# Tokens grouped by expert: 15 pieces of 512 gathered rows in place of 4 blocks times 8 experts

### Which function is being tuned?

```python
x = x + attention(layernorm(x))            # 16 heads, softmax over allowed keys, output projection
z = layernorm(x)
probs = softmax(einsum('bsd,ed->bse', z, gate_w))
topk_probs, topk_idx = top_k(probs, 2)
oh = one_hot(topk_idx, 8)
h = gelu(einsum('bsd,fed,bske->bskf', z, w1, oh) + b1[topk_idx])   # w1: 512 x 8 x 128
y = einsum('bskf,def,bske->bskd', h, w2, oh) + b2[topk_idx]        # w2: 128 x 8 x 512
out = x + sum(y * topk_probs[..., None], axis=-2)
```

### Which lines change?

The expert stage is no longer dense. Each token's two experts give it two slots in a DRAM table that has room for 2048 rows of each expert (`x_sorted`); the normalised row of 128 values goes there by indirect stores from GpSimd, with its token number and gate values (528 bytes). A slot is the count of earlier tokens with the same expert, which a matmul with a triangle of ones gives (`rank`). When all four blocks have been placed, `plan` works out which expert and which 512 rows belong to each of 15 pieces, the most that 4096 rows in 8 groups can need. For each piece GpSimd gathers the rows and that expert's split weights (1 MB, now kept in DRAM by `store_weights` into `w_dram`), TensorE turns the rows, VectorE splits them, the two layers run as before, TensorE turns the result back, VectorE multiplies by the share and GpSimd scatters the rows to `y_dram`, 128 rows a transfer. Within a piece the next piece's rows are turned ahead of `first`, and the result of the one before last ahead of `second`. At the end the two results of each token are read back and added to x. The table is filled with zeros from ScalarE's queue early in the kernel.

```diff
+N_TILES = (TOPK * T + E * (QB - 1)) // QB
...
+        x_sorted = nc.dram_tensor("x_sorted", (XG_ROWS, ROW), F32).ap()
+        w_dram = nc.dram_tensor("w_dram", (E * P, 4 * F), F32).ap()
+        mid_dram = nc.dram_tensor("mid_dram", (T, D), F32).ap()
+        y_dram = nc.dram_tensor("y_dram", (TOPK * T, D), F32).ap()
...
+            sp.wait_ge(mid_stored, 16 * NB)
+            sp.wait_ge(xn2_ready, NB)
+            sp.dma_start(x_sb[:], mid_dram.rearrange("(p i) d -> p i d", i=NT)).then_inc(mid_back, 16)
+            sp.wait_ge(expert_done, N_TILES)
+            for b in range(2):
+                sp.wait_ge(y_sent[b], 16 * TB * ((N_TILES + 1 - b) // 2))
+            for c in range(NB):
+                for k in range(TOPK):
+                    sp.dma_start(y_back[:, k, TB * c:TB * c + TB, :],
+                                 y_dram[T * k:T * k + T, :].rearrange("(p i) d -> p i d", i=NT)[:, TB * c:TB * c + TB, :]
+                                 ).then_inc(y_in[c], 16)
+            for c in range(NB):
+                sp.wait_ge(out_ready, c + 1)
+                sp.dma_start(out.rearrange("a (p i) d -> p (a i) d", i=NT)[:, TB * c:TB * c + TB, :],
+                             x_sb[:, TB * c:TB * c + TB, :]).then_inc(out_stored, 16)
             sp.wait_ge(out_stored, 16 * NB)
...
+            def send_rows(j):
+
+                pool.wait_ge(slots_ready, j + 1)
+                for k in range(TOPK):
+                    for i in range(TB):
+                        nc.gpsimd.indirect_dma_start(x_sorted, bass.IndirectOffsetOnAxis(slots[:, j, k, i:i + 1].bitcast(U32), 0),
+                                                     xn[:, j % 2, i, :], None).then_inc(rows_sent[j], 16)
+
+            def store_weights(e):
+
+                if e >= 2:
+                    pool.wait_ge(w_stored[e % 2], 16 * (e // 2))
                 for layer, w in enumerate((w1T[:, e], w2T[:, e].rearrange("p f d -> p (f d)"))):
-                    hi, lo = (w_parts[:, E - 1 - e, layer, r] for r in range(2))
+                    hi, lo = (w_split2[:, e % 2, layer, r] for r in range(2))
                     nc.gpsimd.tensor_copy(hi, w).then_inc(w_rounded, 1)
                     pool.wait_ge(w_rounded, 2 * e + layer + 1)
                     nc.gpsimd.tensor_tensor(lo, w, hi.bitcast(F32), ALU.subtract).then_inc(w_split, 1)
+                pool.wait_ge(w_split, 2 * e + 2)
+                nc.gpsimd.dma_start(w_dram[P * e:P * e + P, :], w_out[:, e % 2, :]).then_inc(w_stored[e % 2], 16)
+
+            pool.wait_ge(sorted_zeroed, 16)
+            send_rows(0)
+            send_rows(1)
+            pool.wait_ge(wt_read, EARLY_W)
+            pool.wait_ge(misc_read, MISC_USE["expert_weights", W_GROUPS - 1])
+            pool.wait_ge(q_ready, NB)
+            for e in range(E):
+                store_weights(e)
+                if e == 3:
+                    send_rows(2)
+            send_rows(3)
+
+            def load_parts(t):
+                if t >= W_BUFS:
+                    pool.wait_ge(expert_done, t - W_BUFS + 1)
+                nc.gpsimd.indirect_dma_start(w_parts[:, t % W_BUFS].rearrange("p l r f -> p (l r f)"), None, w_dram,
+                                             bass.IndirectOffsetOnAxis(w_index[:, t:t + 1].bitcast(U32), 0)
+                                             ).then_inc(parts_in[t % W_BUFS], 16)
+
+            def load_rows(t):
+                if t >= 2:
+                    pool.wait_ge(x_split, t - 1)
+                nc.gpsimd.indirect_dma_start(x_rows[:, t % 2, :], None, x_sorted.rearrange("(r k) c -> r (k c)", k=TB),
+                                             bass.IndirectOffsetOnAxis(x_index[:, t:t + 1].bitcast(U32), 0)
+                                             ).then_inc(rows_in[t % 2], 16)
+
+            def send_y(t):
+                pool.wait_ge(y_gated, t + 1)
+                for i in range(TB):
+                    nc.gpsimd.indirect_dma_start(y_dram, bass.IndirectOffsetOnAxis(goes_to[:, t, i:i + 1].bitcast(U32), 0),
+                                                 y_rows[:, t % 2, i, :], None, bounds_check=TOPK * T - 1,
+                                                 oob_is_err=False).then_inc(y_sent[t % 2], 16)
+
+            pool.wait_ge(w_stored[0], 16 * E // 2)
+            pool.wait_ge(w_stored[1], 16 * E // 2)
+            pool.wait_ge(plan_w, 1)
+            load_parts(0)
+            for b in range(NB):
+                pool.wait_ge(rows_sent[b], 16 * TOPK * TB)
+            pool.wait_ge(plan_x, 1)
+            load_rows(0)
+            load_parts(1)
+            load_rows(1)
+            for m in range(N_TILES + 2):
+                if m + 2 < N_TILES:
+                    load_rows(m + 2)
+                    load_parts(m + 2)
+                if 0 <= m - 2 < N_TILES:
+                    send_y(m - 2)
...
+            nc.scalar.dma_start(x_sorted.rearrange("(p a) c -> p (a c)", p=P).rearrange("p (a c) -> p a c", c=TB * ROW),
+                                zeros[:].rearrange("p (a c) -> p a c", a=1).to_broadcast([P, XG_ROWS // P // TB, TB * ROW])
+                                ).then_inc(sorted_zeroed, 16)
...
+            act.wait_ge(plan_b1, 1)
+            for m in range(N_TILES + 2):
+                if m >= 2:
+                    act.wait_ge(expert_done, m - 1)
+                    if m >= 4:
+                        act.wait_ge(y_turned, m - 3)
+                    nc.scalar.activation(yT[:, m % 2, :], pv[:], ACT.Identity, bias=b2_of[:, m - 2:m - 1]).then_inc(y_copied, 1)
+                if m < N_TILES:
                     if m >= 2:
                         act.wait_ge(h_low, 2 * m - 2)
-                        act.wait_ge(expert_done, m - 1)
                     for half in range(2):
-                        s = SLOT[n] + half
+                        s = SLOT[N_STEPS + m] + half
                         act.wait_ge(ring_filled, s + 1)
                         for k in range(2):
                             f = 2 * half + k
                             ins = nc.scalar.activation(h_sb[:, m % 2, f, :], ring[:, s % 3, k, :], ACT.Gelu_apprx_tanh,
-                                                       bias=b1T[:, FT * (m % E) + f:FT * (m % E) + f + 1])
+                                                       bias=b1_of[:, m, f:f + 1])
...
+                    meta = xn[:, a % 2, :, :]
+                    nc.vector.tensor_copy(meta[:, :, D], kidx[:, tiles])
+                    nc.vector.tensor_copy(meta[:, :, D + 1], top_f[:, :, 0])
+                    nc.vector.tensor_copy(meta[:, :, D + 2], top_p[:, :, 0])
+                    step(nc.vector.tensor_tensor(meta[:, :, D + 3], top_p[:, :, 1], top_p[:, :, 0], ALU.subtract))
+                    step(nc.vector.tensor_tensor(picked[:], chosen[:, 0], chosen[:, 1], ALU.add))
                     for i in range(TB):
-                        ins = nc.vector.tensor_scalar(gate2[:, i, :], eidx[:], top_f[:, i, 1:2], top_p[:, i, 1:2],
-                                                      ALU.is_equal, ALU.mult)
-                    for i in range(TB):
-                        ins = nc.vector.tensor_scalar(gates[:, i, :], eidx[:], top_f[:, i, 0:1], top_p[:, i, 0:1],
-                                                      ALU.is_equal, ALU.mult)
-                    step(ins)
-                    nc.vector.tensor_tensor(gates[:], gates[:], gate2[:], ALU.add).then_inc(gates_ready, 1)
-                if what == "gates_turn":
-                    dve.wait_ge(misc_filled, MISC_USE[what, a])
-                    if a:
-                        dve.wait_ge(gT_stored[a - 1], 16)
-                    nc.vector.tensor_copy(gT[:], misc[0:E, :]).then_inc(misc_read, 1)
-                if what == "x_split":
-                    if a >= 2:
-                        dve.wait_ge(ring_filled, SLOT[N_STEPS + E * (a - 1)])
-                    x_in_block = xnT[:, QB * a:QB * a + QB]
-                    step(nc.vector.tensor_copy(x_parts[:, a % 2, 0], x_in_block))
-                    nc.vector.tensor_tensor(x_parts[:, a % 2, 1], x_in_block, x_parts[:, a % 2, 0].bitcast(F32),
-                                            ALU.subtract).then_inc(x_split, 1)
-                if what in ("b2_add", "y_turn"):
-                    nc.vector.tensor_tensor(x_sb[:, tiles, :], misc4, x_sb[:, tiles, :], ALU.add).then_inc(misc_read, 1)
+                        ins = nc.vector.tensor_tensor(passed[:, TB * a + i + 1, :], passed[:, TB * a + i, :], picked[:, i, :], ALU.add)
+                        if i < TB - 1:
+                            step(ins)
+                    ins.then_inc(picked_ready, 1)
...
+                if what == "rank":
+
+                    rank_ps = misc[:, 0:TB * E].rearrange("p (i e) -> p i e", e=E)
+                    if a == NB - 1:
+                        nc.vector.tensor_copy(count[:], misc[:, TB * E:TB * E + E])
+                    nc.vector.tensor_tensor(place_f[:], rank_ps, ebase[:].rearrange("p (a e) -> p a e", a=1)
```

(216 more changed lines are left out.)

156 lines of the change are left out of this document (76 added, 80 removed).

### Where does the old version spend its time?

How to read it: one execution, slowest core, us unless ns; L and a number is a source line. 1 busy time by engine, 2 the same in 40 slices (tenths; PEclk the granted TensorE clock), 3 DMA queues, 4 the chain that set the end, 5 groups by cost and what they waited for, 6 DMA issues and landing times.

```text
span 532.7 us, 8957 instructions
## 1 busy us (share of the span) xinstructions
PE 483.6 (91%) x3416; PEld 253.7 (48%) x3416; DVE 317.0 (60%) x704; ACT 446.3 (84%) x552; POOL 56.2 (11%) x56
## 2 busy tenths in 40 slices
PE   1976979879999998999999999999999999999995
PEld 1865222222313232221312222278888888888884
DVE  6888683586534655433332124279887768776674
ACT  1559889878898998999999999998787798878873
POOL 5110000200000006000001300195000000000000
PEclk9988999999999999999999999999999999999999
DMA  7502000000000100000000300011113112111210
GB/s 200 173 3 60 25 18 19 11 7 11 9 9 11 60 11 2 13 8 3 6 6 3 69 0 12 1 30 41 60 41 72 47 39 71 51 41 40 80 39 20
DMA packets 17739, 18.96 MB, mean 36 GB/s; under 512 B 2256, under 2 KB 11392, under 8 KB 17568
## 3 DMA queue, kind: packets, MB, share of 16 engines
q1 hardware_dynamic: 17696, 18.39, 12.8%
HBM read 15.17 MB, written 1.11 MB: 31 GB/s over the span
## 4 chain that ended last, share of the span: by engine, by line
PE 50%; ACT 23%; issue 9%; DVE 4%; ACTq 0%; DVEq 0%
ACT probs L507 22%; PE ring L1120 16%; PE pv L1137 16%; PE pv L1099 9%; PE ring L1082 5%; PE misc L920 2%; DVE probs L894 2%; PE misc L1030 1%; PE misc L1009 1%; PE misc L1019 1%; PE ring L1137 0%; DVE norm L904 0%; DVE x_sb L871 0%; DVE rs L554 0%; DVE h_lo L883 0%
## 5 line engine op out<-in xcount | busy, mean ns | idle before, releaser
L507 ACT ACTIVATE probs<-ring 128x1024 f32<-128x1024 f32 (+10 forms) x316 | 270.4, 1016 | 22.6 <-PE ring L1082 21.9
L1099 PE MATMUL pv<-probs,v_op 128*32 128x512 f32 (+11 forms) x1376 | 158.6, 533 | 10.0 <-DVE probs L894 8.6
L1082 PE MATMUL ring<-q_op,k_op 64*128 64x512 bf16 (+11 forms) x688 | 106.3, 348 | 12.6 <-ACT probs L507 6.2
L519 ACT ACTIVATE h_sb<-ring,b1T 128x512 f32<-128x512 f32 x128 | 80.8, 682 | 28.2 <-PE ring L1120 28.1
L894 DVE TENSOR_TENSOR probs<-probs,mask 128x400 f32<-128x400 f32 (+11 forms) x76 | 47.4, 645 | 84.7 <-ACT probs L507 84.5
L1082 PEld LDWEIGHTS ring<-q_op,k_op 64*128 64x128 bf16 x688 | 26.9, 93 | 140.1 <-ACT probs L507 119.5
L1120 PE MATMUL ring<-x_parts,w_parts 128*128 128x512 f32 x384 | 92.6, 390 | 0.0
L883 DVE TENSOR_TENSOR h_lo<-h_sb,h_hi 128x1024 fp32r<-128x1024 f32 x64 | 80.6, 1259 | 16.8 <-ACT h_hi L524 16.1
L1137 PE MATMUL pv<-h_hi,w_parts 128*128 128x512 f32 x248 | 82.7, 394 | 0.0
L1120 PEld LDWEIGHTS ring<-x_parts,w_parts 128*128 128x128 f32 x384 | 72.0, 188 | 15.9 <-issue 1.0
L524 ACT CAST h_hi<-h_sb 128x1024 fp32r<-128x1024 f32 x64 | 67.3, 1051 | 2.0
(11 more groups left out here) (132 smaller groups left out, 336.6 us busy)
## 6 DMA issues: line engine op xcount, KB each, us to landing
gb<-gates_dram SPq DMA_DIRECT2D x32, 256.0 KB, 3.2
raw<-in_L_ffn_w_dram SPq DMA_DIRECT2D x16, 256.0 KB, 3.0
sums<-o_sb SPq DMA_DIRECT2D x128, 16.0 KB
x_sb<-_attn_hidden_states_dram SPq DMA_DIRECT2D x4, 256.0 KB, 3.6
limrow<-limit_dram SPq DMA_DIRECT2D x1, 1024.0 KB, 8.9
out_dram<-x_sb SPq DMA_DIRECT2D x4, 256.0 KB, 2.4
wqkv<-in_L_attn_Wq_dram SPq DMA_DIRECT2D x1, 64.0 KB, 3.6
wqkv<-in_L_attn_Wk_dram SPq DMA_DIRECT2D x1, 64.0 KB, 3.4
```

The source lines that it names most:

```text
L507: nc.scalar.activation(to, of, ACT.Exp).then_inc(ring_drained, 1)
L519: ins = nc.scalar.activation(h_sb[:, m % 2, f, :], ring[:, s % 3, k, :], ACT.Gelu_apprx_tanh, bias=b1T[:, FT * (m % E) + f:FT * (m % E) + ...
L1082: ins = nc.tensor.matmul(to, k_op[rows, 2 * g + c, P * kt:P * kt + P], q_op[rows, u % 2, c, c0:QB], start=True, stop=True, tile_position=( ...
L1099: ins = nc.tensor.matmul(pv[32 * k:32 * k + 32, c0:QB], v_op[:, kt, col:col + 32], probs[:, n % 3, k, c0:QB], start=(kt == 0), stop=(kt == ...
```

### What were the times without the change?

| | |
|---|---|
| Median of 3 runs | 534.51 us (533.69 to 535.01) |
| The profiled execution's own time | 534.47 us |
| Its span in the profile | 532.7 us |
| Mean granted TensorE clock | 0.992 |
| Busy: TensorE, ScalarE, VectorE, GpSimd | 483.6, 446.3, 317.0, 56.2 us |
| 344 to 392 us: TensorE, ScalarE, VectorE busy | 48.00, 40.76, 41.84 us |
| 438 to 485 us: TensorE, ScalarE, VectorE busy | 47.00, 38.28, 36.18 us |

### What happened to the run time?

The kernel now needs 3.7% more time.

| | before | after |
|---|---|---|
| Median | 534.76 us (533.69 to 535.72, 4 runs) | 554.52 us (553.45 to 555.59, 4 runs) |
| Ratio to before, 95% interval | | 1.037 (1.0337 to 1.0403) |
| Profiled span | 532.7 us | 551.7 us |
| Mean granted TensorE clock | 0.992 | 0.913 |

What follows compares the result with a forecast made beforehand. TensorE was taken to set the time where the change acts. First piece at 396 us, 112 us of pieces, 6 us for the last second layer and 24 us behind sum to 538 us; range 518 to 568 us.

Steps and rivals of the forecast that it cites:

- The balance it drew: Whole kernel: the expert stage's gain of 62 us is about eaten by 52 us ahead and 18 us behind.
- GpSimd's issuing: In the pieces: six indirect transfers each, for which no row has a price; could hold a piece at 9 us or more.
- the 7.5 us set for one: Expert stage: each of 15 pieces takes 7.5 us, 112 us in all, which removes some 62 us.
- the chain ahead: From the end of the scores near 345 us to the first piece, which starts near 396 us rather than 344 us.
- the part behind: After the last second layer: turn, gate and stores 10 us, read back 10 us, addition and store 4 us; about 24 us.
- From the last first layer to the end of the last second layer: End of the expert stage: the last piece's second layer, which lags, adds 6 us.
- the others: Ahead of the experts: reciprocals 5 us, projection and norm 9 us, turn and logits 4 us, choice and rank 8 us.
- The gather, turn and split: Last step ahead of the first piece: its rows are gathered, turned and split in 6 us.
- The scatters and their landing: Ahead of the experts, after choice and rank: eight scatters and their landing take 11 us.
- The copy and move of the sums: Start of the serial part ahead, after the scores near 345 us: 8 us, as before.
- TensorE's need: Each piece: two layers (5.44 us) and two groups of four turns at 0.60 us, 6.6 us at the least.
- The strongest other way: Pieces: six transfers hide beneath TensorE, 6.8 us a piece, chains 5 us shorter together, end 523 us; no separate chance given.

### Why was the prediction right: slower, with the time in its range?

The forecast was 538 us, from 518 to 568 us, with slower the likelier side at 0.53; the time was 554.52 us against 534.76 us. The balance it drew held in kind: fewer pieces, their gain eaten up by a serial chain ahead and behind. But its sum lay only 3.5 us above the 534.5 us of the kernel before, and what decided the sign, GpSimd's issuing, had no price of its own in it, so the sign was partly luck. It was 16.5 us low. The 14 steps from the first to the last piece took 9.1 us more than at the 7.5 us set for one, the chain ahead 4.9 us more and the part behind 2.4 us more; 2.8 us are the difference between the median and the profiled span, which the sum left out. From the last first layer to the end of the last second layer it had set 2.7 us too much.

**The main cause.** The change takes 17 of 32 expert steps away, but it puts a serial chain of some 57 us ahead of the experts, and GpSimd must issue six indirect transfers for each of the 15 pieces that are left; that, at 8.96 us a piece in steady state, sets the pace in place of TensorE and turns a gain into a loss of 3.7%. With the four indirect stores of a piece replaced by one plain store from SyncE's queue, to fixed rows and so not to the right tokens, a piece took 6.40 us and the kernel 522.66 us, 31.9 us less than 554.52 us and 2.3% below the kernel before. A kernel that stores to the right rows and keeps that pace was not tried. With two thirds of TensorE's expert matmuls left out the time stayed at 555.60 us, and with a quarter of the weights' bytes at 552.04 us, so neither TensorE nor the bytes held the pieces.

**The serial chain ahead (predicted 52 us, measured 57 us).** The forecast had the first piece start near 396 us rather than 344 us; it started at 400.9 us. This is the largest cost of all, and the reason why taking away half of the expert work gained so little even at the better pace. The kernel before with only its expert steps held back until all tokens were routed took 568.94 us, 34.75 us more than it did unaltered. The kernel after adds scatters, gather, turn and split: 20.8 us from the first scatter at 380.03 us to the first layer. Three steps were sized too low; the others came out 2 us shorter together. The gather, turn and split, set at 6 us, took 8.4 us (392.41 to 400.85 us); the last 1.1 us of that went by while the first layer stood behind the turn of the second piece's rows. The scatters and their landing, set at 11 us, took 12.4 us. The copy and move of the sums was taken at 8 us, as before, and took 10.7 us (345.36 to 356.03 us) while GpSimd was storing weights of 1 MB. In the kernel that only held the experts back, without such stores, it took 7.5 us. Whether the stores cause it was not tried.

**The pace of a piece (predicted 7.5 us, measured 8.15 us on average, 8.96 us in steady state).** This is the step that failed. The forecast left GpSimd's issuing without a price, since no row of before had one, and took 7.5 us from no row, somewhat above TensorE's need; that issuing could hold a piece at 9 us or more it named only as the reason for the width of its range. An indirect transfer that nothing stretches holds GpSimd for about 1.0 us (0.94 to 1.04 us in the pieces) and is followed by 0.30 us, so six make 7.8 us: 7.84 us was measured with VectorE's remainder cut to a quarter of its columns. The other 1.1 us come from that remainder operation at its full length, and shortening it took the kernel from 554.52 us to 542.52 us. Over 14 steps the term was 9.1 us too low. TensorE's need, estimated at 6.6 to 6.8 us, was close: 6.4 us was measured where TensorE set the pace.

**The part behind (predicted 24 us after the last second layer, measured 26.4 us).** It runs from 525.3 us, when TensorE ends that layer, to the span's end at 551.7 us. Two pieces of stores still stand in GpSimd's queue then, issuing ends at 536.2 us, and the read back, addition and store take the rest. With the stores moved to SyncE the whole part behind the last first layer was 7.2 us shorter.

**The strongest other way (523 us, if the six transfers hid beneath TensorE).** With four of the six moved away GpSimd no longer held the pieces, and the kernel took 522.66 us. The condition named was the one that decided the sign, but that the two times agree within 0.4 us is luck: the first layer came at 401.94 us, 5.9 us later than in the sum, and a piece took 6.4 us in place of 6.8 us.

### What carries over to other kernels?

Grouping rows by expert removes arithmetic but puts a barrier between routing and experts, a point that every token must have passed before any expert may start: price it from the rows of the last block's chain, since in this kernel nothing was left to run beneath it (34.75 us for the barrier alone). Count the indirect transfers per piece, multiply by the 1.3 us that GpSimd took for one here, and set that against the arithmetic of a piece; where a transfer goes to a place known ahead, try it on another queue. When a wait names a DMA, look at when its issuer came to issue it before blaming bandwidth.

### What did the runs show of the hardware?

In these kernels an indirect transfer that GpSimd began well inside a VectorE operation with both inputs in SBUF ended 0.85 us after that operation did, in place of 0.98 us after its own start. In the kernel after, one begun at 458.14 us under a remainder (the subtraction that forms `h_lo`) that ended at 459.13 us ended at 459.98 us; in the kernel with the shortened remainder, one begun at 461.80 us under a remainder that ended at 461.99 us ended at 462.84 us. One begun before the remainder was not stretched (448.29 us, 0.98 us, with the remainder from 448.59 us), and neither was one under a VectorE operation that has one of its inputs in PSUM (466.24 us, 0.98 us, with the split of the turned rows running until 466.48 us). The Trainium skill, in "SBUF — State Buffer", section "Who interferes with whom", says that a VectorE instruction with two SBUF inputs contends with a GpSimd instruction that reads SBUF. By that rule a transfer that reads its list of indices from SBUF would wait, and the trace agrees (1.84 us instead of 0.98 us); which of a transfer's own accesses is held, no run here shows. The same section of the Trainium skill infers that such an operation does not stall the making of descriptors, the lists of addresses that a transfer works from. For these indirect transfers the measurement decides, and they were held up.

TensorE's granted clock was 0.50, which is the 1.2 GHz level, between 360 and 400 us, where it was busy 7.5 of 40 us. The first piece's first layer took 4.51 us instead of the 3.00 us of later ones, and of the five first layers in the steady state that came after TensorE had waited some 2.4 us for rows, four took 4.1 to 4.6 us (granted clock 0.63 to 0.71) and one 3.00 us. In the steady state that did not move the end, as GpSimd set the pace: with the matmuls of the experts cut to a third and the clock at 0.861 on average, the time was the same within 1.1 us. The 1.5 us of the first piece lie in the serial chain, and what they cost was not tried.
